# Start order, edge lists and last steps of a graph-attention and feed-forward kernel on one Trainium2 core

## The chip, the cores and the metric

The kernel runs on one core of one Trainium2 chip. The metric is the device time of one execution in microseconds; less is better. Engines are named as in the profile: PE is the tensor engine's matmul, PEld its weight load, DVE is VectorE, ACT is ScalarE, POOL is GpSimd, SP is SyncE, which here only issues DMAs. POOL issues the indirect DMAs (gathers and scatters of rows).

## What is computed

The input is x, 10,000 rows of 512 float32 values, and 2,500 edges (src, dst) sorted by dst. A first layer computes a graph attention: q, k, v are projections of the layer-normed rows, each edge has eight scores, which are softmaxed over the edges with the same dst, and the weighted sums of v go through Wo. Then come two layer norms around a small feed-forward layer, then a second feed-forward layer with quantised weights and activations. Cut to what matters:

```python
h = layernorm(x)
e = einsum('ehd,ehd->eh', (h @ Wk)[src], (h @ Wq)[dst]) / sqrt(64)
attn = softmax of e over the edges with the same dst
o = segment_sum(attn * (h @ Wv)[src], dst) @ Wo
u = layernorm(h + o) * g1 + b1_
f = relu(u @ W1 + b1) @ W2 + b2
x = x + layernorm(u + f) * g2 + b2_
x = x + bitlinear(round(relu(bitlinear(layernorm(x), w_up))), w_down)
```

A row with no edge ending in it (7,500 rows at least) has o = 0, so it needs no attention.

## The kernel before

Rows are worked in units of 256 (two tiles of 128 rows). There are 30 node units (rows that are the dst of no edge, listed on the chip) and 10 edge units of 256 edges each; the last edge of each run with one dst stands for its row. So there are 40 units in all. Each engine has its own instruction stream, written out by hand, and waits on semaphores.

**The row pipeline.** In step t unit t is gathered and normalised, unit t-1 goes through the first feed-forward layer, unit t-2 is normed and squared, unit t-3 goes through the quantised layer and unit t-4 is added up and scattered. `step` on each engine lists these stages in its order. On VectorE that is stage_A (statistics, L325, or L351 and L355 for an edge unit), stage_H (L438), aggregate, stage_E (L385), hidden_low (L444), x1_mean (L391), stage_G (L418 to L431, six small instructions that quantise the hidden values), stats_s (L361), stage_F1 (L396, the row maximum of the squares), aggregate_s, powers (L402 to L406), stage_D (L375). `gap(...)` calls between the stages place the attention's work. Steps run from -4 to 43.

**The attention** of edge unit i takes three steps (`m_body`). POOL gathers its rows (L872, four gathers of 128 rows), VectorE takes statistics (L482), POOL computes the scale (L879 to L884), ACT normalises (L699), PE transposes (L1073) and projects (L1088), ACT copies out (L710), POOL multiplies k and q (L889), PE adds up scores (L1096), VectorE runs the softmax as scans over the sorted edges (edge_exponents, edge_weights, edge_low), PE spreads the weights (L1119), VectorE weighs and scans the values (L524, L528) into `aT`. The last `m_body`, with i = 10, has only the work of unit 9 left. Its three steps are 26, 27 and 28; step 29 is the last node unit and step 30 the first edge unit.

**Start.** SP loads the edge lists, then Wk and Wq, then the destinations spread over 40 partitions, 14 small weights (`w_in`), Wv, and then stores the row table (L221) once VectorE has computed it. POOL fills constants and cuts them with `affine_select` (L780): the identity, a triangle, head masks. It counts these on `set_g` up to SET_G = 12; PE's first transpose (L927) of the edge lists and VectorE wait for all of them. POOL then gathers the first edge unit's rows. VectorE works through the lists (L239 to L277), where L273 and L277 build two one-hot arrays for the table of rows. PE adds up the weights for the quantised layer at L945 between projections. VectorE's weights_a waits for the 14 small weights.

**Edge lists.** `fill_rows` on POOL reads the row table at two index columns per edge unit (indirect DMAs, counted on `tg_s`) one iteration after the unit's own; `edge_rows` on VectorE (L309 to L320) turns all of them into gather and scatter indices of the edge units in step 29. POOL's gather of unit 30 waits for it (L834).

**Output product.** SP loads Wo after the last projection, and copies each edge unit's `aT` (L231) to a place from which PE multiplies it with Wo (edge_output, L1128), from step 29 on.

**End.** In steps 41 to 43 no new unit enters. POOL's `scatter_rows` waits for both halves of a unit's result (L845) and issues two scatters (L848).

Of the kernel before, what the change touches and what calls it, by code (L numbers as in the profile page):

```python
# [32 lines left out]
def gnn_ffn_kernel(nc, x, src, dst, Wq, Wk, Wv, Wo, ln1_g, ln1_b, ln2_g, ln2_b, W1, b1, W2, b2, w_up, w_down, out):  # L33
# [5 lines left out]
    E = src.shape[0]  # L39
# [19 lines left out]
    MLEN = 3  # L59
    M_ITERS = EDGE_UNITS  # L60
    NSTEP0 = MSTEP0 + MLEN * (M_ITERS + 1)
    SET_G = 12
    LO = 32
    HP = LO + H
    F_ITERS = (EDGE_UNITS - 2) // 2
# [9 lines left out]
    with es:  # L75
# [119 lines left out]
        @block.sync  # L195
        def _(sp):
            col = lambda v: v.rearrange("(k p) -> p k", p=P)
            mat = lambda m: m.rearrange("(k p) f -> p k f", p=P)
            row = lambda v: v.unsqueeze(0)

            sp.wait_ge(set_v, 1)
            for at, v, n in ((0, dst, E), (SRC_AT, src, E), (NXT_AT, dst[1:E], E - 1)):
                full = n // P
                sp.dma_start(in_i[at:at + full, :], v[0:full * P].rearrange("(t p) -> t p", p=P)).then_inc(l_in, 16)
                sp.dma_start(in_i[at + full:at + full + 1, 0:n - full * P], v[full * P:n].unsqueeze(0)).then_inc(l_in, 16)
            for t, v in ((wk_sb, Wk), (wq_sb, Wq)):
                sp.dma_start(t[:], mat(v)).then_inc(qkv_in, 16)
            sp.wait_ge(set_v, 2)
            sp.dma_start(dstrow_i[:, 1:E + 1], dst.partition_broadcast(HP)).then_inc(row_in, 16)
            for t, v in ((w1_sb, mat(W1)), (g2_bc, ln2_g.partition_broadcast(P)),  # L210
                         (bln2_bc, ln2_b.partition_broadcast(P)), (g1_col, col(ln1_g)), (bln1_col, col(ln1_b)),
                         (wd_raw, mat(w_down)), (wu_raw, w_up)):
                sp.dma_start(t[:], v, allow_slow_non_contiguous=True).then_inc(w_in, 16)
            for c in range(3):
                sp.dma_start(b1_col[c * FF:(c + 1) * FF, :], b1.rearrange("(p k) -> p k", k=1)).then_inc(w_in, 16)
                sp.dma_start(w2f[c * FF:(c + 1) * FF, :], W2[:, :]).then_inc(w_in, 16)
            sp.dma_start(w2f[3 * FF:, :], row(b2)).then_inc(w_in, 16)
            sp.dma_start(wv_sb[:], mat(Wv)).then_inc(wv_in, 16)

            sp.wait_ge(tab_s, 3)  # L220
            sp.dma_start(t_dram.rearrange("(t c) one -> t (c one)", c=P), table_i[:]).then_inc(tt_out, 16)  # L221
            sp.wait_ge(set_v, 10)
            sp.dma_start(w2e[3 * FF + 1:, :].bitcast(F32), w2lo[3 * FF:3 * FF + 1, :]).then_inc(blo_in, 16)

            sp.wait_ge(qk_pe, 4 * M_ITERS)
            sp.dma_start(wo_sb[:], mat(Wo)).then_inc(wo_in, 16)
            sp.wait_ge(sc_s, 4 * M_ITERS + 4)
            for k in range(EDGE_UNITS):
                if k > 1:
                    sp.wait_ge(o_pe, 2 * (k - 1))  # L230
                sp.dma_start(aC[k % 2], aT[:, :, k * ROWS + 1:(k + 1) * ROWS + 1]).then_inc(aC_s[k % 2], 16)  # L231

        @block.vector
        def _(dve):
# [211 lines left out]
            def step(q, par, k=None, gaps={}):  # L447
# [9 lines left out]
                else:  # L457
                    run(0, stage_A_edge, k)
                    run(0, aggregate, k)
                    run(4, stage_H)  # L460
                gap("A")
                run(2, stage_E)
                run(1, hidden_low)
                run(2, x1_mean)
                gap("E")
                for n in range(1, 6):
                    run(3, stage_G, n)
                gap("G6")
                gap("G7")
                run(3, stage_G, 6)  # L470
                run(1, stats_s)
                run(2, stage_F1)
                run(1, aggregate_s)
                powers(q, par, live)
                gap("F1")
                run(1, stage_D, 0)
                run(1, stage_D, 1)
# [110 lines left out]
            def m_body(h, r, first=False, last=False):  # L588
                i = 2 * h + r
                now = lambda f, *a: nothing if last else lambda: f(i, *a)  # L590
                before = lambda f, *a: nothing if first else lambda: f(i - 1, *a)
                seq = lambda *fs: lambda: [f() for f in fs]
                step(*m_step(h, r, 0), gaps={"E": now(edge_stats), "F1": before(edge_exponents)})
                step(*m_step(h, r, 1), gaps={"E": before(edge_weights), "F1": before(edge_low)})
                step(*m_step(h, r, 2), gaps={"stats": before(edge_weigh, 0), "A": before(edge_scan, 0),
                                             "E": seq(before(edge_weigh, 1), before(edge_weigh, 2),
                                                      before(edge_scan, 1), before(edge_scan, 2)),
                                             "G6": before(edge_weigh, 3), "G7": before(edge_scan, 3)})
# [8 lines left out]
                m_body(h, 1)  # L607
            m_body(M_ITERS // 2, 0, last=True)
            for t in range(NSTEP0, NODE_UNITS):
                step(*divmod(t, 2), gaps={"E": edge_rows if t == NODE_UNITS - 1 else nothing})  # L610
            for t in range(NODE_UNITS, NODE_UNITS + 4):
                step(*divmod(t, 2), k=t - NODE_UNITS)
            with dve.Fori(2, F_ITERS) as i:
# [149 lines left out]
        @block.gpsimd  # L763
        def _(pool):
            G = nc.gpsimd
            G.memset(ident[:], 0.0)
            G.memset(headsel[:], 0.0)
            G.memset(tri[:], 1.0)
            G.iota(iota_e[:], [[P, ETILES]], base=FREE, channel_multiplier=1, allow_small_or_imprecise_dtypes=True)
            G.iota(iota_t[:], [[1, P]], base=0, channel_multiplier=P, allow_small_or_imprecise_dtypes=True)  # L770
            G.iota(iota_c[:], [[1, P]], base=0, channel_multiplier=0, allow_small_or_imprecise_dtypes=True)
            G.iota(iota_n[:], [[P, NCOL]], base=0, channel_multiplier=1, allow_small_or_imprecise_dtypes=True)
            for t in hexp:
                last = G.memset(t, 1.0)
            last.then_inc(set_g, 1)
            done = iter(range(1, SET_G))

            def select(t, compare_op, fill, base, pattern, channel_multiplier):
# [2 lines left out]
                                channel_multiplier=channel_multiplier).then_inc(set_g, 1)  # L781

            select(ident[:], ALU.not_equal, 1.0, 0, [[-1, P]], 1)
            select(tri[:], ALU.is_gt, 0.0, 0, [[1, P]], -1)

            half = P // 2
# [55 lines left out]

            def scatter_rows(u):
                par = u % 2
                pool.wait_ge(res_s, 2 * u + 2)  # L845
                pool.nop(nofuse=True)
                for j in range(2):
                    G.indirect_dma_start(out[:, :], bass.IndirectOffsetOnAxis(ap=sct_i[:, 2 * u + j:2 * u + j + 1], axis=0),  # L848
                                         res[par][:, j, :], None, bounds_check=N - 1,
                                         oob_is_err=False).then_inc(odone[par], 16)  # L850
# [48 lines left out]
            def m_body(i):  # L899
# [6 lines left out]
                              "R": now(edge_scale)})  # L906
                step(t + 1, gaps={"R": following(gather_edges, 0, 3),
                                  "r3": now(edge_prod, 0)})
                step(t + 2, gaps={"r1": now(edge_prod, 1), "R": seq(following(gather_edges, 3, 4), before(fill_rows))})

            pool.wait_ge(idx_s, 3)
            gather_edges(0, 0, 4)
# [9 lines left out]
        def _(pe):  # L922
            T = nc.tensor
            def edge_lists():
                pe.wait_ge(set_g, SET_G)
                pe.wait_ge(idx_s, 2)
                T.transpose(TP[0][:, 0:IN_ROWS], in_f[:], ident[0:IN_ROWS, 0:IN_ROWS]).then_inc(idx_pe, 1)  # L927
                pe.wait_ge(idx_s, 6)
                pe.wait_ge(set_v, 3)
                T.matmul(TP[1][:, 0:ETILES], tri[:], islast[:], start=True, stop=True)  # L930
                T.matmul(TP[1][:, P:P + ETILES], ones[:], islast[:], start=True, stop=True).then_inc(idx_pe, 1)

            def node_lists():
                pe.wait_ge(hot_s, 2)
                for e in range(ETILES):
                    last = T.matmul(FB[0][0:TR, 0:P], hot_hi[:, e, :], hot_lo[:, e, :], start=(e == 0), stop=(e == ETILES - 1))
# [267 lines left out]
```

## Time and profile before

| | |
|---|---|
| Median of 3 runs | 724.55 us (724.22 to 725.35) |
| The profiled execution's own time | 726.71 us |
| Its span in the profile | 724.9 us |
| PE busy | 607.8 us, 84% |
| DVE busy | 609.3 us, 84% |
| POOL busy | 516.3 us, 71% |
| ACT busy | 436.0 us, 60% |
| DMA | 63.33 MB, mean 87 GB/s |

The span is the part of the execution that the profiler's records cover. Rows of the timeline give start, duration, engine, line of the kernel and shapes; a bracket at the end gives the idle time of the engine just before the row and what ended it. No bracket means that the engine did not wait.

### The profile page before, as it was taken

What the parts mean: (1) busy time and instruction counts of PE and PEld (TensorE: products, weight loads), DVE (VectorE), ACT (ScalarE), POOL (GpSimd) and SP (SyncE); (2) the same over time, 40 slices, a digit from 0 to 9 for tenths busy, and PEclk for the clock granted to TensorE, in tenths of its full rate; (3) what the DMA queues carried; (4) which work ended last, traced back from release to release, by engine and by line L of the source; (5) the groups of instructions that cost most, each with busy time, mean ns of one, the idle gap of its engine ahead of it and who ended that gap; (6) DMA issues with size and microseconds to landing.
All of it is one profiled execution on the core that took longest, in us unless ns stands there. A gap on an engine that the chain in (4) does not pass through costs nothing.

```text
span 724.9 us, 11801 instructions
## 1 busy us (share of the span) xinstructions
PE 607.8 (84%) x3238; PEld 438.3 (60%) x3238; DVE 609.3 (84%) x1619; ACT 436.0 (60%) x803; POOL 516.3 (71%) x645
## 2 busy tenths in 40 slices
PE   1599999988898989889889899889569999999520
PEld 0487776766676767668667777667345555555410
DVE  5635799799898998998998998988988999999861
ACT  0216585675775775875865856856566576675630
POOL 7236877778788787787787788686767777777541
PEclk9999998998998998998989989989779999999765
DMA  7313223132132132132232231113133323332111
GB/s 218 102 56 94 66 58 96 58 95 82 59 103 73 60 102 74 58 105 72 89 114 72 76 113 58 58 60 116 60 116 126 137 90 123 116 126 76 59 39 42
DMA packets 27048, 63.33 MB, mean 87 GB/s; under 512 B 6589, under 2 KB 11845, under 8 KB 26958
## 3 DMA queue, kind: packets, MB, share of 16 engines
q0 software_dynamic: 16640, 51.96, 22.5%
q1 hardware_dynamic: 10358, 10.84, 4.7%
q8 instruction: 15, 0.25, 0.1%
q14 instruction: 35, 0.29, 0.1%
HBM read 37.02 MB, written 21.01 MB: 80 GB/s over the span
## 4 chain that ended last, share of the span: by engine, by line
PE 39%; DVE 26%; issue 17%; ACT 8%; POOL 6%; DVEq 1%; DMA 1%; ACTq 0%; POOLq 0%
PE bank L1088 21%; PE bank L1011 4%; PE bank L993 4%; DVE sb L385 4%; DVE sb L438 3%; DVE sb L375 3%; ACT sb L644 2%; DVE sb L351 2%; DVE sb L361 2%; PE bank L1119 2%; PE bank L1031 2%; PE bank L1106 1%; ACT sb L699 1%; PE bank L1020 1%; DVE sb L528 1%
## 5 line engine op out<-in xcount | busy, mean ns | idle before, releaser
L1088 PE MATMUL bank<-sb 128*128 128x256 f32 x640 | 158.8, 406 | 0.7 <-ACT sb L704 0.7
L1088 PEld LDWEIGHTS bank<-sb 128*128 128x128 f32 x640 | 128.1, 205 | 21.2 <-ACT sb L704 1.1
L839 POOL DMA_INDIRECT sb<-in_x_dram,sb x80 | 88.5, 1106 | 29.4 <-issue 26.0
L848 POOL DMA_INDIRECT out_dram<-sb x80 | 83.3, 1042 | 33.2 <-issue 22.8
L809 POOL TENSOR_TENSOR sb<-sb 128x1024 f32<-128x1024 f32 x40 | 94.3, 2357 | 9.1 <-DVE sb L375 9.1
L637 ACT ACTIVATE sb<-sb 128x512 int16<-128x512 f32 x80 | 60.7, 805 | 64.0 <-POOL sb L825 64.0
L659 ACT ACTIVATE sb<-bank,sb 128x256 f32<-128x256 f32 x160 | 77.1, 562 | 23.1 <-PE bank L993 22.8
L1011 PE MATMUL bank<-sb 128*96 128x256 f32 x320 | 84.3, 409 | 0.7 <-issue 0.7
L814 POOL TENSOR_TENSOR sb<-sb 128x6 f32<-128x6 f32 x41 | 57.1, 1392 | 34.2 <-DVE sb L406 33.9
L438 DVE SCALAR_TENSOR_TENSOR sb<-bank,sb 128x512 f32<-128x512 f32 x80 | 55.9, 739 | 23.3 <-PE bank L1020 23.2
L1106 PE MATMUL bank<-sb 128*128 128x256 f32 x320 | 73.9, 384 | 0.0
L1128 PE MATMUL bank<-sb 128*128 128x512 f32 x160 | 73.2, 600 | 0.0
L1011 PEld LDWEIGHTS bank<-sb 128*96 128x96 f32 x320 | 51.8, 171 | 24.8 <-issue 10.3
L1106 PEld LDWEIGHTS bank<-sb 128*128 128x128 f32 x320 | 59.3, 190 | 10.2 <-issue 2.8
L629 ACT ACTIVATE sb<-sb 128x512 f32<-128x512 f32 x80 | 60.8, 807 | 4.9 <-POOL sb L802 3.8
L651 ACT ACTIVATE sb<-sb 128x512 f32<-128x512 f32 x80 | 56.8, 712 | 7.6 <-DVE sb L391 7.0
L385 DVE SCALAR_TENSOR_TENSOR sb<-sb 128x512 f32<-128x512 f32 x80 | 57.6, 756 | 1.9 <-issue 0.5
L872 POOL DMA_INDIRECT sb<-in_x_dram,sb x40 | 43.4, 1086 | 19.5 <-issue 11.3
L800 POOL TENSOR_TENSOR sb<-sb 128x2 f32<-128x2 f32 x40 | 35.9, 898 | 29.8 <-DVE sb L336 26.3
L375 DVE SCALAR_TENSOR_TENSOR sb<-bank,sb 128x512 f32<-128x512 f32 x80 | 56.2, 743 | 0.3
L710 ACT ACTIVATE sb<-bank 128x512 f32<-128x512 f32 x40 | 23.6, 589 | 53.9 <-PE bank L1088 53.9
L699 ACT ACTIVATE sb<-sb 128x512 f32<-128x512 f32 x40 | 29.3, 803 | 38.3 <-POOL sb L884 38.3
(188 smaller groups left out, 1241.2 us busy)
## 6 DMA issues: line engine op xcount, KB each, us to landing
sb<-sb SPq DMA_DIRECT2D x10, 512.0 KB, 3.3
sb<-in_x_dram,sb POOLq DMA_INDIRECT x120, 3.6
out_dram<-sb POOLq DMA_INDIRECT x80, 3.0
sb<-in_L_gnn_Wk_dram SPq DMA_DIRECT2D x1, 1024.0 KB, 5.7
sb<-in_L_gnn_Wq_dram SPq DMA_DIRECT2D x1, 1024.0 KB, 8.9
sb<-in_L_gnn_Wv_dram SPq DMA_DIRECT2D x1, 1024.0 KB, 6.3
sb<-in_L_gnn_Wo_dram SPq DMA_DIRECT2D x1, 1024.0 KB, 5.5
sb<-in_dst_dram SPq DMA_DIRECT2D x1, 390.6 KB
```

The lines of the kernel that those rows point to most:

```text
L375: V.scalar_tensor_tensor(sg[:, j, :], FB[j][:], mv2[par][:, j, 0:1], g2_bc[:], ALU.subtract, ALU.mult).then_inc(sg_s, 1)
L385: V.scalar_tensor_tensor(x1[par][:, j, :], sg[:, j, :], pwo[1 - par][:, j:j + 1], xb[par][:, j, :], ALU.mult, ALU.add, accum_out=xsum[par] ...
L438: V.scalar_tensor_tensor(res[par][:, j, :], FB[j][:], rs2[par][:, j:j + 1], x1[par][:, j, :], ALU.mult, ALU.add).then_inc(res_s, 1)
L629: A.activation(xn[:, j, :], rows[:, j, :], ACT.Identity, bias=Rm[par][:, j:j + 1], scale=R[par][:, j:j + 1]).then_inc(xn_s, 1)
L659: A.activation(uT[:, k, :], TP[k // 2][:, (k % 2) * ROWS:(k % 2 + 1) * ROWS], ACT.Identity, bias=bln1_col[:, k:k + 1], scale=g1_col[:, k:k ...
L809: G.tensor_tensor(xb[par][:], xin[par][:], bc_rows(bln2_bc, 2), ALU.add).then_inc(xb_s, 1)
L839: G.indirect_dma_start(xin[par][:, j, :], None, x[:, :], bass.IndirectOffsetOnAxis(ap=rows_i[:, 2 * u + j:2 * u + j + 1], axis=0)).then_in ...
L848: G.indirect_dma_start(out[:, :], bass.IndirectOffsetOnAxis(ap=sct_i[:, 2 * u + j:2 * u + j + 1], axis=0), res[par][:, j, :], None, bounds ...
L1011: last = T.matmul(SMZ[0:3 * FF, 0:ROWS], w1g[:, k, :, :].rearrange("p c f -> p (c f)"), uT[:, k, :], start=(k == 0), stop=(k == KC - 1))
L1088: last = T.matmul(EB[m % 2][:, side * ROWS:(side + 1) * ROWS], w[:, k, m * P:(m + 1) * P], hT[:, side, k, :], start=(k == 0), stop=(k == K ...
L1106: last = T.matmul(EB[r][:, mm * ROWS:(mm + 1) * ROWS], wv_sb[:, k, m * P:(m + 1) * P], hT[:, 0, k, :], start=(k == 0), stop=(k == KC - 1))
L1128: last = T.matmul(EB[j][:], aC[par][:, c, j * P:(j + 1) * P], wo_sb[:, c, :], start=(c == 0), stop=(c == KC - 1))
```

## The change

- SP: Wq is loaded only when the first edge unit's four gathers have landed (`egl` 64), and with it everything behind it on SP: the spread destinations, the small weights, Wv, and the table's store.
- POOL: the identity is zeroed and cut first. SET_G is 13. PE's first transpose waits for two counts, the triangle product for four, and node_lists for all.
- VectorE: `edge_rows` moves from step 29 (gap E) to step 27 (gap F1, behind `edge_low` and ahead of stage_D). POOL's `fill_rows` for unit i moves to iteration i from iteration i + 1.
- SP: the copy of unit k of `aT` waits for the scans of unit k, not of all units.
- VectorE, steps 41 to 43: stage_F1 and powers come ahead of stage_G.
- POOL: each half of a unit is scattered when its own half of the result is done.

```diff
@@ SP
-            for t, v in ((wk_sb, Wk), (wq_sb, Wq)):
-                sp.dma_start(t[:], mat(v)).then_inc(qkv_in, 16)
+            sp.dma_start(wk_sb[:], mat(Wk)).then_inc(qkv_in, 16)
+            sp.wait_ge(egl, 64)
+            sp.dma_start(wq_sb[:], mat(Wq)).then_inc(qkv_in, 16)
...
-            sp.wait_ge(sc_s, 4 * M_ITERS + 4)
             for k in range(EDGE_UNITS):
                 if k > 1:
                     sp.wait_ge(o_pe, 2 * (k - 1))
+                sp.wait_ge(sc_s, 4 * k + 8)
@@ VectorE, step
                 gap("A")
+                drain = isinstance(num(q, par), int) and num(q, par) > UNITS
                 run(2, stage_E)
                 run(1, hidden_low)
                 run(2, x1_mean)
                 gap("E")
+                if drain:
+                    run(2, stage_F1)
+                    powers(q, par, live)
                 for n in range(1, 6):
                     run(3, stage_G, n)
...
                 run(1, stats_s)
-                run(2, stage_F1)
-                run(1, aggregate_s)
-                powers(q, par, live)
+                if not drain:
+                    run(2, stage_F1)
+                    run(1, aggregate_s)
+                    powers(q, par, live)
@@ VectorE, m_body and the steps after it
-                step(*m_step(h, r, 1), gaps={"E": before(edge_weights), "F1": before(edge_low)})
+                step(*m_step(h, r, 1), gaps={"E": before(edge_weights),
+                                             "F1": seq(before(edge_low), edge_rows if last else nothing)})
...
-                step(*divmod(t, 2), gaps={"E": edge_rows if t == NODE_UNITS - 1 else nothing})
+                step(*divmod(t, 2))
@@ POOL
-            G.memset(ident[:], 0.0)
-            G.memset(headsel[:], 0.0)
-            G.memset(tri[:], 1.0)
+            G.memset(ident[:], 0.0).then_inc(set_g, 1)
...
-            for t in hexp:
-                last = G.memset(t, 1.0)
-            last.then_inc(set_g, 1)
...
             select(ident[:], ALU.not_equal, 1.0, 0, [[-1, P]], 1)
+            G.memset(headsel[:], 0.0)
+            G.memset(tri[:], 1.0)
+            for t in hexp:
+                last = G.memset(t, 1.0)
+            last.then_inc(set_g, 1)
+            next(done)
             select(tri[:], ALU.is_gt, 0.0, 0, [[1, P]], -1)
...
-                pool.wait_ge(res_s, 2 * u + 2)
-                pool.nop(nofuse=True)
                 for j in range(2):
+                    pool.wait_ge(res_s, 2 * u + 1 + j)
+                    pool.nop(nofuse=True)
...
-                step(t + 2, gaps={... "R": seq(following(gather_edges, 3, 4), before(fill_rows))})
+                step(t + 2, gaps={... "R": seq(following(gather_edges, 3, 4), now(fill_rows))})
@@ PE
-                pe.wait_ge(set_g, SET_G)
+                pe.wait_ge(set_g, 2)
                 pe.wait_ge(idx_s, 2)
                 T.transpose(TP[0][:, 0:IN_ROWS], in_f[:], ident[0:IN_ROWS, 0:IN_ROWS]).then_inc(idx_pe, 1)
+                pe.wait_ge(set_g, 4)
...
             def node_lists():
+                pe.wait_ge(set_g, SET_G)
```

## Rows read from the trace of the kernel before

**Rows 1.** The page, its part on engines: busy time and share of the span.

```profile
PE 607.8 (84%) x3238; PEld 438.3 (60%) x3238; DVE 609.3 (84%) x1619; ACT 436.0 (60%) x803; POOL 516.3 (71%) x645
```

**Rows 2.** The timeline, 0 to 45 us: start us, us, engine, line.

```profile
4.90 0.22 DVE L239 CAST sb<-sb 84x128 f32<-84x128 int32 x1 [2.45 <-DMA sb<-in_dst_dram]
...
8.42 0.40 PE L927 MATMUL bank<-sb 84*128 84x84 f32 x1 [8.42 <-POOL sb L795]
...
10.08 1.18 POOL L872 DMA_INDIRECT sb<-in_x_dram,sb  x1 [1.72 <-DVE sb L247]
...
12.78 1.80 DVE L273 TENSOR_TENSOR sb<-sb 128x1580 bf16<-128x1580 f32 x1
12.84 2.57 POOL L872 DMA_INDIRECT sb<-in_x_dram,sb  x1 [0.31 <-issue]
...
14.71 2.82 DVE L277 TENSOR_TENSOR sb<-sb 128x2560 bf16<-128x2560 f32 x1
...
15.71 2.64 POOL L872 DMA_INDIRECT sb<-in_x_dram,sb  x1 [0.30 <-issue]
...
21.95 2.47 DVE L482 BATCH_NORM_STATS2 sb<-sb 128x6 f32<-128x512 f32 x4 [4.42 <-DMA sb<-in_x_dram,sb]
...
33.09 9.08 PE L1088 MATMUL bank<-sb 128*128 128x256 f32 x32 [0.69 <-ACT sb L704]
```

**Rows 3.** Landing: POOL's eight L872 gathers of 0 to 60 us, and the page's Wq load.

```profile
DMA to landing us min/median/max: 3.3/5.1/7.6
...
sb<-in_L_gnn_Wq_dram SPq DMA_DIRECT2D x1, 1024.0 KB, 8.9
```

**Rows 4.** The timeline of SP's queue: Wq, and the last load of the start.

```profile
3.67 0.51 SPq L207 DMA_DIRECT2D sb<-in_L_gnn_Wq_dram  x1
...
17.98 0.38 SPq L218 DMA_DIRECT2D sb<-in_L_gnn_Wv_dram  x1
```

**Rows 5.** The timeline, 40 to 60 us: PE's weight sums and a product on POOL.

```profile
42.01 0.28 PE L945 MATMUL bank<-sb 128*128 128x2 f32 x2
...
46.56 0.72 POOL L889 TENSOR_TENSOR sb<-sb 128x256 f32<-128x256 f32 x1 [1.82 <-ACT sb L710]
```

**Rows 6.** The timeline of steps 27 to 30.

```profile
519.36 0.61 PE L1020 MATMUL bank<-sb 32*128 32x512 bf16 x2 [4.88 <-DVE sb L375]
...
540.84 4.31 PE L1128 MATMUL bank<-sb 128*128 128x512 f32 x8
...
541.75 0.17 DVE L311 TENSOR_TENSOR sb<-sb 128x20 int32<-128x20 int32 x1
...
542.62 0.17 DVE L320 TENSOR_TENSOR sb<-sb 128x20 int32<-128x20 int32 x1
...
545.38 0.23 DVE L418 SCALAR_TENSOR_TENSOR sb<-bank,sb 128x64 f32<-128x64 f32 x1 [2.59 <-PE bank L978]
...
551.23 1.40 DVE L351 SCALAR_TENSOR_TENSOR sb<-bank,sb 128x512 f32<-128x512 f32 x2
```

**Rows 7.** The timeline from step 41 to the last scatter.

```profile
698.83 0.23 DVE L418 SCALAR_TENSOR_TENSOR sb<-bank,sb 128x64 f32<-128x64 f32 x1 [1.03 <-PE bank L978]
...
699.56 0.19 ACT L651 ACTIVATION_READ_ACCUMULATOR sb<-sb 128x1 f32 x1
...
700.32 1.21 DVE L396 TENSOR_REDUCE sb<-sb 128x2 f32<-128x1024 f32 x1
...
700.86 0.27 ACT L665 ACTIVATE sb<-bank 64x128 bf16<-64x128 int16 x1 [1.11 <-PE bank L1001]
...
704.07 1.52 ACT L637 ACTIVATE sb<-sb 128x512 int16<-128x512 f32 x2 [2.94 <-POOL sb L825]
...
711.36 1.41 DVE L438 SCALAR_TENSOR_TENSOR sb<-bank,sb 128x512 f32<-128x512 f32 x2 [1.51 <-PE bank L1020]
...
713.63 0.97 POOL L848 DMA_INDIRECT out_dram<-sb  x1 [6.42 <-DVE sb L438]
714.90 0.97 POOL L848 DMA_INDIRECT out_dram<-sb  x1 [0.30 <-issue]
```

More of the change, by code:

```diff
@@ L61, in gnn_ffn_kernel @@
     NSTEP0 = MSTEP0 + MLEN * (M_ITERS + 1)
-    SET_G = 12
+    SET_G = 13
     LO = 32
@@ L908, in m_body @@
                                   "r3": now(edge_prod, 0)})
-                step(t + 2, gaps={"r1": now(edge_prod, 1), "R": seq(following(gather_edges, 3, 4), before(fill_rows))})
+                step(t + 2, gaps={"r1": now(edge_prod, 1), "R": seq(following(gather_edges, 3, 4), now(fill_rows))})
             pool.wait_ge(idx_s, 3)
```

## The prediction

> **What bounds it now.** I read the page first: PE and DVE are both busy 84% of the span [rows 1], so neither average decides, and each of the change's places has to be read in its own stretch. Then the timeline of the start [rows 2]. The edge lists are in at 4.90 (VectorE's cast L239), but PE's transpose L927 begins at 8.42 and its bracket names POOL's last set-up instruction, L795: PE waits for all twelve counts of the set-up, which ends just before, near 8.4. POOL's own gathers (L872) run from 10.08 to 18.35, and VectorE can start on them (L482) at 21.95. From there PE is fed, and L1088 at 33.09 runs on almost without a gap. Then the two stretches that the change touches later: the last attention steps [rows 6] and the drain [rows 7].
>
> **The start: gain 3.2.** PE now waits for two set-up steps, done before 3 by POOL's short instructions, so the lists' arrival decides. L239 ends at 5.12 and L927 can start some 0.04 later, at 5.16 instead of 8.42: 3.26 earlier [rows 2]. VectorE's list work moves by the same amount; its wait for the whole set-up is met near 8.4, about when it gets there, so L273 begins near 9.5 and L277 near 11.45, ending near 14.3. POOL does the same set-up work in another order, ends it again near 8.4, and only then reaches the gathers. So their start gains far less than 3.26: it comes 0.3 to 0.86 after 8.4, that is at 8.7 to 9.25, instead of at 10.08. (0.3 is the idle time ahead of a gather that waits for nothing, as in the bracket of the one at 12.84 [rows 2]; 0.86 is what lies between an instruction's end and an indirect DMA that waited for it, from 712.77 to 713.63 [rows 7].)
>
> How long do four gathers take? Undisturbed one takes 0.97 to 1.18 (the last one of rows 7, the first of rows 2) with 0.3 ahead of it; but the one that began at 12.84, inside VectorE's L273 (12.78 to 14.58), took 2.57 and ended 0.83 after L273, and the next, begun at 15.71 inside L277 (to 17.53), ended 0.82 after that [rows 2]. I read this as: a gather that begins during such a VectorE instruction starts its work when that one ends. After: first gather from about 8.8 to 9.8; second begins in L273 and ends near 11.3 + 0.83 = 12.15; third begins in L277 and ends near 14.3 + 0.82 = 15.1; fourth 15.4 to 16.35. It hardly matters whether the first begins at 8.7 or 9.25. Before, the last gather landed 3.58 after its issue ended (18.35 to 21.93), among the weights. With the queue of weights held back, the least distance from issue to landing, 3.3 with about 0.95 of issue in it, is the nearest row [rows 3]: 2.35. So L482 starts near 18.7 instead of 21.95: gain 3.2. Bounds: only the 3.58 stays, gain 2.0; the first gather also is caught by L273, 1.3 less, gain 2.0; both, 0.75; no gather is held up, issue ends near 13.7 and the gain is 5.9. Statistics, normalisation, transposes and projections follow L482 one from another, so what L482 gains PE gains.
>
> The Trainium skill, page "SBUF — State Buffer", section "Who interferes with whom", infers that tensor_tensor takes only the read side of the port pair that VectorE shares with GpSimd, and so does not hold up descriptor generation. Rows 2 speak against it here: the two long gathers end 0.83 and 0.82 behind two tensor_tensors. By that page the two long gathers would have another cause, and the time would be that of rival 2.
>
> **Weights behind the gathers: 0.** SP's list from Wq on took from 3.67 to 18.36, 14.7 [rows 4]. It now starts at about 18.75 and ends by 33.4. Wq is the first: even at the 8.9 that it took to land [rows 3] it is there at 27.7, and PE wants it at 33.09 - 3.2 = 29.9 [rows 2]. The other weights (14 loads) land by about 35.5, if the last needs the gathers' 2.35; PE wants their sums (L945) at 42.01 - 3.2 = 38.8 [rows 5], and two short VectorE reductions stand between, taken at 1 us: cover 2.3. Wv is wanted only behind all of L1088's first runs. What gives cover is PE's run of L1088; without it each microsecond of lateness would cost one.
>
> **Table fills one iteration earlier: 0.** `fill_rows` adds two indirect DMAs in iteration 0, 2 x 1.27 = 2.5 by the nearest rows [rows 7], behind a wait for the table's store. POOL idles 1.82 just there, ahead of L889 [rows 5], so that product is some 0.7 late; the next product on POOL waits several us for PE, so it is hidden. The store sits behind all weights on SP: issued near 33.6, landed by about 40; POOL asks for it near 41.5. Later iterations have as many fills as before, and step 28 has two fewer, where POOL waited for VectorE anyway.
>
> **Edge lists from step 29 to step 27: costs 1.0.** They are eight VectorE instructions from 541.75 to 542.79, 1.04 in all [rows 6]. In step 29 VectorE then idles 2.59 for PE (L418), which runs L1128 without a gap; and the gather that waited for them feeds L351 at 551.23, which shows no idle time. So they cost nothing there and removing them frees nothing. In step 27 they go ahead of `stage_D`; PE's L1020 at 519.36 had idled 4.88 for just that stage's instruction, L375 [rows 6]. The chain runs through VectorE there, and 1.04 goes onto it. Bounds 0 and 1.1; I take 1.0. A gain from the earlier gather is excluded by L351's row.
>
> **Copies per unit: 0.** L1128 at 540.84 has no bracket, so the first copy was not awaited; its wait now ends sooner, and from the third on `o_pe` decides as before. 1 MB moves into the time of Wo's load; the gather landing then is needed some 3 us later.
>
> **The drain: gain 1.1.** In step 41 L396 begins at 700.32, behind `stage_G` of unit 38, although ACT's second square, ended with its accumulator read at 699.75, is all that it needs [rows 7]. First in line it begins at 699.79: 0.53 sooner, and POOL's powers and ACT's quantisation (L637 at 704.07) follow. Next late is unit 38: L396's 1.21 and two short `powers` instructions put the start of its `stage_G`, L418, from 698.83 to about 701.3, 2.45 later; its eviction L665, which stands ahead of L637 on ACT, then ends at 701.13 + 2.45 = 703.6 and L637 begins there. Gain 0.5; bounds 0 and 0.53. Scatter by halves: the first half of L438 ends at 712.11 instead of 712.77 for both. The first scatter follows its data by 0.86, the second follows the first by 1.27, with perhaps 0.2 more for its own wait: 0.4 to 0.65, I take 0.6. Elsewhere the scatters are not on the chain.
>
> **Sum:** -3.2 + 1.0 - 0.5 - 0.6 = -3.3. The profiled execution took 726.71 with a span of 724.9; it would be 723.4. The median of the three runs is 724.55, 2.2 below that one; the same difference gives 721.3.
>
> **Rivals.** Two tenths of a per cent, about what a measurement of this kernel can tell from no change, is 1.45.
> 1. The gathers land no sooner than before, or the first is caught too: start 0.75 to 2.0, net -0.9 to -2.1, 722.4 to 723.7. For it: landing was as slow as 7.6 from issue [rows 3]. Against: after Wk nothing else loads. 14%.
> 2. VectorE holds no gather back, and it was the weights in the DMA engines that stretched two of them: start 5.9, net -6.0, 718.5. For it: those gathers were issued while weights were loading. Against: the 0.83 and 0.82. 8%.
> 3. The 1.0 in step 27 is taken up somewhere, as PE, ACT or POOL turn out to be late at L375 too: net -4.3, 720.3. For it: VectorE's 84% [rows 1] say that the chain leaves it in parts of the span. Against: PE's 4.88. 10%.
> 4. The other side: the late weights become the wait. If SP's list and the loads land not at 35.5 but after 41.1, PE stands at L945 for more than the 3.3 won; the point of decision is a landing at 37.8 (38.8 less the 1 of VectorE), from which each microsecond costs one. At 43 it would be 5.2 later and the net +1.9, 726.5. For it: these loads are many and small, and wait behind Wq. Against: before, all of them were issued beside Wk and the gathers, 2 MB more, in the same 14.7. 5%.
> 5. The change does not act at the start, since the gathers end no earlier behind POOL's set-up and VectorE's long instructions: start 0, net -0.1, 724.4. 3%.
>
> The forecast has 60%, with 720.3 to 722.4 as its own range (it holds the bounds of the drain, 0.4 of the landing, and the runs' own spread, 724.22 to 725.35). The range 719.2 to 723.7 leaves out rivals 2, 4 and 5 and some of the edges. Faster by over 1.45 is the forecast, rivals 2 and 3 and part of rival 1: 0.80; within 1.45: 0.15; slower 0.05.
>
> **What would show it.** Right: L927 near 5.2; first L872 near 8.8 and the last ended near 16.4, two of them stretched; L482 near 18.7; first L1088 near 29.9 and no idle time at L945; PE's wait for L375 in step 27 near 5.9; L396 begins before L418 in step 41; the last two scatters 1.3 apart, starting 0.86 after the first half. Wrong: PE idle at L1088 or L945 in the first 45 us; four gathers of 1 us; the distance from PE's last edge transposition to the end unchanged.

## The result: 0.9% faster, more than forecast

| | before | after |
|---|---|---|
| Median of 10 runs each | 724.99 us (720.93 to 728.27) | 718.11 us (715.71 to 720.47) |
| Ratio | | 0.9905, 95% interval 0.9882 to 0.9928 |
| The profiled execution's own time | 726.71 us | 720.47 us |
| Its span | 724.9 us | 718.7 us |
| PE / DVE busy | 607.8 / 609.3 us | 602.2 / 611.5 us |
| Mean granted clock of PE | 0.916 | 0.926 |

The time fell by 6.9 us, beyond the low end of the range (719.2). The direction was right, the size was not. Of the figures on record rival 2's, 718.5, lies nearest, but by luck: its mechanism is refuted below. A repetition of the changed kernel gave 719.13 (6 runs) against 725.86 (17 runs), 0.9887 [0.9852, 0.9921]. All kernels below are compared with the kernel before on the same chip. One execution of the kernel before in the last group (729.85 us) was in a slower state and is left out of the ratios.

The timeline of the start, after, answers to [rows 2, 4]:

```profile
5.09 0.22 DVE L240 CAST sb<-sb 84x128 f32<-84x128 int32 x1 [2.64 <-DMA sb<-in_dst_dram]
...
5.46 0.38 PE L935 MATMUL bank<-sb 84*128 84x84 f32 x1 [5.46 <-DVE sb L240]
...
8.86 1.18 POOL L880 DMA_INDIRECT sb<-in_x_dram,sb  x1 [0.61 <-issue]
9.74 1.80 DVE L274 TENSOR_TENSOR sb<-sb 128x1580 bf16<-128x1580 f32 x1
10.34 2.04 POOL L880 DMA_INDIRECT sb<-in_x_dram,sb  x1 [0.30 <-issue]
11.67 2.83 DVE L278 TENSOR_TENSOR sb<-sb 128x2560 bf16<-128x2560 f32 x1
12.69 2.63 POOL L880 DMA_INDIRECT sb<-in_x_dram,sb  x1 [0.30 <-issue]
...
15.62 0.95 POOL L880 DMA_INDIRECT sb<-in_x_dram,sb  x1 [0.30 <-issue]
...
19.12 0.39 SPq L208 DMA_DIRECT2D sb<-in_L_gnn_Wq_dram  x1
19.12 2.47 DVE L488 BATCH_NORM_STATS2 sb<-sb 128x6 f32<-128x512 f32 x4 [4.63 <-DMA sb<-in_x_dram,sb]
...
30.26 3.35 PE L1098 MATMUL bank<-sb 128*128 128x256 f32 x7 [0.69 <-ACT sb L711]
...
39.50 0.28 PE L955 MATMUL bank<-sb 128*128 128x2 f32 x2
```

The start went as forecast, row by row: PE's transpose at 5.46 (forecast 5.2), the first gather at 8.86 (8.8), the second and third stretched and ending 0.84 and 0.82 after L274 and L278, the last ended at 16.57 (16.35), statistics at 19.12 (18.7), PE's first run of L1098, before L1088, at 30.26 (29.9). Against [rows 2] that is 2.83 sooner. PE's weight sums, L955, show no idle time, as forecast. Wq, issued at 19.12, took 5.5 us to land in place of 8.9 [rows 3].

The table's fills now stand in iteration 0 on POOL, and the product behind them shows no idle time. It begins 1.77 sooner than in [rows 5], where the start alone would make it 2.83, so the fills make it 1.06 late (forecast 0.7):

```profile
42.55 0.99 POOL L904 DMA_INDIRECT sb<-t_table,sb  x1 [0.30 <-issue]
43.84 0.94 POOL L904 DMA_INDIRECT sb<-t_table,sb  x1 [0.30 <-issue]
44.79 0.74 POOL L897 TENSOR_TENSOR sb<-sb 128x256 f32<-128x256 f32 x1
```

The timeline of step 27 after, where the edge lists now are (to [rows 6]):

```profile
511.43 0.18 DVE L312 TENSOR_TENSOR sb<-sb 128x20 int32<-128x20 int32 x1
...
512.30 0.17 DVE L321 TENSOR_TENSOR sb<-sb 128x20 int32<-128x20 int32 x1
512.39 1.40 DVE L376 SCALAR_TENSOR_TENSOR sb<-bank,sb 128x512 f32<-128x512 f32 x2
...
513.94 0.61 PE L1030 MATMUL bank<-sb 32*128 32x512 bf16 x2 [5.84 <-DVE sb L376]
```

They are the eight instructions ahead of L376, and PE's wait for it is 5.84 where it was 4.88: 0.96 more, as forecast. The end (to [rows 7]):

```profile
694.32 1.22 DVE L397 TENSOR_REDUCE sb<-sb 128x2 f32<-128x1024 f32 x1 [2.05 <-ACT sb L658]
...
695.73 0.23 DVE L419 SCALAR_TENSOR_TENSOR sb<-bank,sb 128x64 f32<-128x64 f32 x1
...
697.77 0.27 ACT L672 ACTIVATE sb<-bank 64x128 bf16<-64x128 int16 x1 [3.48 <-PE bank L1011]
698.09 1.52 ACT L644 ACTIVATE sb<-sb 128x512 int16<-128x512 f32 x2
...
705.38 1.41 DVE L439 SCALAR_TENSOR_TENSOR sb<-bank,sb 128x512 f32<-128x512 f32 x2 [1.51 <-PE bank L1030]
707.94 0.97 POOL L856 DMA_INDIRECT out_dram<-sb  x1 [5.17 <-issue]
709.21 0.97 POOL L856 DMA_INDIRECT out_dram<-sb  x1 [0.30 <-issue]
```

The row maximum, L397, comes first and ACT's L644 starts behind the late eviction L672, as the drain part of the prediction said. But the first of the last scatters begins 2.56 after L439's start; before it was 2.27 [rows 7]: later, not 0.6 sooner.

**Where the 6.2 of the two profiled executions lies.** VectorE's row maximum (L396, after L397) runs once a step; its start in each step, after less before, tells where time is won. The distance from one start to that of step n is called the length at n below.

| start of the row maximum in step | 2 | 18 | 23 | 25 | 26 | 28 | 40 | 41 | end of span |
|---|---|---|---|---|---|---|---|---|---|
| after less before, us | -2.49 | -2.22 | -3.56 | -3.55 | -6.37 | -5.43 | -5.46 | -6.00 | -6.22 |

The lengths at 28 (+0.95, edge lists) and 41 (-0.54, drain) are in the forecast. Those at 19 to 23 (-1.34 together) and at 26 (16.46 us before, 13.64 after: -2.82) are in none of its terms. The windows of two stretches there show what differs. Before (busy time and count of PE, PEld, DVE, ACT, POOL, then PE's granted clock, DMA share, GB/s):

```profile
430.00:450.00 20.00, 20.00 (x110) 15.82 (x108) 16.27 (x47) 12.11 (x23) 15.52 (x19) 0.93 0.27 87
470.00:490.00 20.00, 18.15 (x86) 13.09 (x84) 16.31 (x42) 11.22 (x21) 16.45 (x21) 0.83 0.17 54
```

After:

```profile
430.00:450.00 20.00, 19.48 (x109) 14.85 (x107) 18.68 (x52) 11.73 (x23) 17.27 (x23) 1.00 0.24 79
470.00:490.00 20.00, 17.99 (x107) 14.06 (x108) 17.16 (x47) 13.56 (x26) 16.89 (x21) 1.00 0.43 139
```

A mean of 0.83 over 20 us is a stretch at 1.2 GHz among 2.4 GHz; PE's matmuls of L1088 begin 0.43 apart in such a stretch and 0.22 apart outside it. Before, such a stretch falls into almost every attention iteration of three steps. The page's slices show it too, before:

```profile
PEclk9999998998998998998989989989779999999765
```

and after, where seven nines stand ahead of the two sevens of the last attention steps:

```profile
PEclk9999998998998998998989999999779999999765
```

Three steps with such a stretch took 51.1 us before (lengths at 21 to 23: 16.31 + 17.55 + 17.23), three without one 48.5 after (at 23 to 25: 15.58 + 16.28 + 16.60), and the length at 26 differs by 2.8: so a stretch costs 2.6 to 2.8 us. The first of these comparisons sets other steps side by side; over the same steps, 21 to 23, the change took 49.2, since it is 0.5 longer at 21.
### The profile page after: what moved, and what is told of

Read it like the earlier page. It is cut to its first block, busy times and chain, and to the rows that moved or that the text cites. A ratio compares the mean times of both kernels' runs of the same rounds, so it can differ in the third digit from the quotient of the medians.

```text
span 718.7 us, 11850 instructions
## 1 busy us (share of the span) xinstructions
PE 602.2 (84%) x3238; PEld 434.3 (60%) x3238; DVE 611.5 (85%) x1619; ACT 435.0 (61%) x803; POOL 515.6 (72%) x645
## 4 chain that ended last, share of the span: by engine, by line
PE 37%; DVE 26%; issue 18%; ACT 9%; POOL 7%; DVEq 1%; DMA 0%; ACTq 0%; POOLq 0%
PE bank L1098 20%; PE bank L1021 4%; DVE sb L386 4%; DVE sb L439 3%; PE bank L1003 3%; DVE sb L376 3%; ACT sb L651 2%; DVE sb L352 2%; DVE sb L362 2%; PE bank L1129 2%; PE bank L1041 2%; PE bank L1116 1%; ACT sb L706 1%; ACT sb L644 1%; PE bank L1030 1%
## 5 line engine op out<-in xcount | busy, mean ns | idle before, releaser
L1098 PE MATMUL bank<-sb 128*128 128x256 f32 x640 | 156.6, 402 | 0.7 <-ACT sb L711 0.7
L1098 PEld LDWEIGHTS bank<-sb 128*128 128x128 f32 x640 | 126.4, 202 | 20.4 <-ACT sb L711 1.1
L644 ACT ACTIVATE sb<-sb 128x512 int16<-128x512 f32 x80 | 60.7, 806 | 66.4 <-POOL sb L833 66.4
L439 DVE SCALAR_TENSOR_TENSOR sb<-bank,sb 128x512 f32<-128x512 f32 x80 | 55.9, 739 | 19.4 <-PE bank L1030 19.4
L1116 PEld LDWEIGHTS bank<-sb 128*128 128x128 f32 x320 | 59.3, 190 | 10.2 <-issue 2.8
L636 ACT ACTIVATE sb<-sb 128x512 f32<-128x512 f32 x80 | 60.8, 807 | 5.1 <-POOL sb L810 4.1
L658 ACT ACTIVATE sb<-sb 128x512 f32<-128x512 f32 x80 | 56.8, 711 | 7.4 <-DVE sb L392 7.0
L376 DVE SCALAR_TENSOR_TENSOR sb<-bank,sb 128x512 f32<-128x512 f32 x80 | 56.2, 743 | 0.3
L362 DVE BATCH_NORM_STATS2 sb<-bank 128x6 f32<-128x512 f32 x80 | 51.5, 687 | 0.3 <-PE bank L1047 0.3
```

The costliest lines, as they stand in the source:

```text
L376: V.scalar_tensor_tensor(sg[:, j, :], FB[j][:], mv2[par][:, j, 0:1], g2_bc[:], ALU.subtract, ALU.mult).then_inc(sg_s, 1)
L439: V.scalar_tensor_tensor(res[par][:, j, :], FB[j][:], rs2[par][:, j:j + 1], x1[par][:, j, :], ALU.mult, ALU.add).then_inc(res_s, 1)
L644: A.activation(qi[:, j, :], x1[par][:, j, :], ACT.Identity, bias=Kb[par][:, j:j + 1], scale=K[par][:, j:j + 1]).then_inc(qm_s, 1)
L1098: last = T.matmul(EB[m % 2][:, side * ROWS:(side + 1) * ROWS], w[:, k, m * P:(m + 1) * P], hT[:, side, k, :], start=(k == 0), stop=(k == K ...
L1116: last = T.matmul(EB[r][:, mm * ROWS:(mm + 1) * ROWS], wv_sb[:, k, m * P:(m + 1) * P], hT[:, 0, k, :], start=(k == 0), stop=(k == KC - 1))
```

## The experiments

Ratios are with the kernel before of the same group of runs, with 95% intervals. "Low" is the time at the lower clock level in a run, worked out as above.

**The start alone, and all the rest alone.** The diff's parts for SP's Wq wait, the identity and SET_G; and the diff without them.

> Only the start: SP's order with the wait for the gathers, and the identity first. Parts that add: -2.8 (ratio 0.996), L482's counterpart near 19.1. If the shift of the whole program moves low-clock stretches off the work, -5 to -7 (0.992) with the start alone.

> Everything but the start. Parts that add: +1.0 - 0.5 - 0.6 = -0.1 (ratio 1.000). If a part that I costed at nothing (copies per unit, fills one iteration earlier) carries the missing gain: -3 to -4 (0.995).

Measured: start alone 721.58 (6 runs), 0.9927 [0.9901, 0.9953], -5.3 us, low 115 to 122, as in the kernel before; again in a later group 721.17 (6 runs), 0.9909 [0.9874, 0.9943], -6.6, low 115 to 121 in all runs but one. The rest alone 722.75 (12 runs), 0.9945 [0.9922, 0.9969], -4.0, low 104 to 111. So the start is worth more than its forecast 3.2 and more than the 2.83 of the two profiles, and the rest, forecast at -0.1, is worth 4.0. Both had to be explained.

> The start alone, measured again, since the first time gave -5.3 (1.9 either way) where the traces read -2.8. The chain alone: ratio 0.996. If moving the whole program by 2.8 also changes where low-clock stretches fall on average: 0.992 to 0.993 again.

**Single parts of the rest.**

```diff
# fills_only: POOL
-  step(t + 2, gaps={... before(fill_rows)})
+  step(t + 2, gaps={... now(fill_rows)})
# fills_lists: the same, and edge_rows in step 27
# halves_only: POOL's scatter_rows waits for each half
# copies_only: SP's copies wait per unit
```

> Only fill_rows one iteration earlier. Chain alone: 0 (ratio 1.000), clock 0.916 to 0.921. If the fills' place is what changes the clock: -4 (0.9945), clock near 0.926, step 26 13.6 long.

> The fills and the edge lists in step 27. Chain alone: +1.0 over fills_only. If the longer wait of TensorE in step 27 also keeps it at the low level longer in step 29 (in the run with the lists back in step 29 that step was 1.4 shorter): +2.4 over fills_only.

> Only the scatter by halves (in all 40 units). Chain alone: -0.6 in the drain, nothing before (ratio 0.999), mean granted clock as before, 0.916 to 0.921. If this part is what keeps low-clock stretches off the attention iterations of steps 21 to 26: -4 (0.9945), clock near 0.926, step 26 13.6 long instead of 16.5.

> Only the copies' waits per unit. Both theories: 0 (ratio 1.000), clock as before, since the copies first move in step 26. A third theory, that the earlier copies let something start sooner: a gain of 1 or more.

| kernel | median (runs) | ratio | low |
|---|---|---|---|
| fills early | 721.95 (10) | 0.9937 [0.9908, 0.9967] | 105 to 109 |
| fills early, lists in step 27 | 724.73 (12) | 0.9977 [0.9951, 1.0004] | 108 to 113 |
| scatter by halves | 726.7 (12) | 0.9986 [0.9958, 1.0013] | 120 to 128, one run 101 |
| copies per unit | 726.09 (12) | 1.0 [0.9972, 1.0028] | 121 to 122 |

The kernel before took 727.18 (33 runs) beside them. The whole surprise of the rest is in the fills, -4.6, the one part costed at nothing; the edge lists take 2.8 of it back; the copies show nothing, as forecast, within 2 us either way. For the halves the time is inconclusive, but the trace is not: their first scatter begins 1.61 after L438 where it was 2.27, 0.66 sooner, as forecast.

**What the fills do.** Their own place (the rows above) hides them. But from step 18 on the trace differs. POOL's two row gathers there, before:

```profile
357.45 1.44 POOL L839 DMA_INDIRECT sb<-in_x_dram,sb  x1 [0.59 <-issue]
359.19 0.95 POOL L839 DMA_INDIRECT sb<-in_x_dram,sb  x1 [0.30 <-issue]
```

With the fills early alone:

```profile
355.42 1.44 POOL L839 DMA_INDIRECT sb<-in_x_dram,sb  x1 [0.59 <-issue]
358.48 1.15 POOL L839 DMA_INDIRECT sb<-in_x_dram,sb  x1 [1.63 <-issue]
```

POOL stands 1.33 longer between them, for nothing that the profile shows. All six kernels with early fills do this, and none of the other twelve has it (in held_gather and start_held the memset stands there instead). In the changed kernel the length at 19 is then 18.24 in place of 17.68, at 21 16.81 in place of 16.31, and the low stretches that before fell behind steps 21 and 24 are absent. Does the pause cause that, or something else in the fills? The next kernel is the one before with a pause of the same size at the same place and nothing of the change:

```diff
                 for j in range(2):
+                    if u == 19 and j == 1:
+                        G.memset(spare[:], 0.0)
                     G.indirect_dma_start(xin[par][:, j, :], None, x[:, :],
```

> The kernel before with one added instruction: POOL fills an unused buffer for about 1.2 us between the two gathers of unit 19, in step 18, where the kernels with early fills show POOL idle 1.63 instead of 0.30. If that single pause, through the clock, is what the early fills gained: step 19 0.5 longer, step 26 13.6 instead of 16.5, mean clock near 0.926, ratio near 0.994 (-4.5). If the fills gain in another way: ratio 1.000 to 1.001, clock 0.916 to 0.921.

```profile
358.41 1.43 POOL L842 DMA_INDIRECT sb<-in_x_dram,sb  x1 [0.59 <-issue]
359.84 1.19 POOL L841 MEMSET sb<- 128x1280 f32 x1
361.20 1.42 POOL L842 DMA_INDIRECT sb<-in_x_dram,sb  x1 [0.17 <-issue]
```

Measured: 722.79 (8 runs) against 727.28 (13), 0.9939 [0.9919, 0.9959], -4.4, low 104 to 108. Its length at 26 is 13.64 as after the change, and its windows of the two stretches read

```profile
430.00:450.00 20.00, 20.00 (x116) 15.76 (x116) 18.52 (x52) 12.15 (x24) 16.72 (x22) 1.00 0.30 102
470.00:490.00 20.00, 17.98 (x104) 13.43 (x104) 18.77 (x50) 12.73 (x24) 17.15 (x21) 1.00 0.27 85
```

Added work that does nothing gains what the early fills gain. A pause of that size at that place is enough for the whole gain of the fills, by way of PE's clock. The length at 26 alone is no proof of it: start_again, start_late_3 and weights_behind have 13.65 there without any pause, and low 114 to 115 in those executions. What only the kernels with the pause show is that the stretch in steps 21 to 23 is absent too, and low totals of 113 or less in every run.

**Is it any pause?** The same memset in step 22 (`u == 23`):

> The same pause as in held_gather (1.2 us of POOL between two gathers), but in step 22 (unit 23) in place of step 18. Theory A (a pause of this size on POOL breaks the pattern wherever it falls): -4.4, as in held_gather, with a low-clock total of 104 to 111 us. Theory B (it is the place against the stretches that decides): smaller, about 0 to -2.7, or a loss of up to 1.2. Theory C (the pause itself costs, and held_gather won by its spare buffer, not by its place): -4.4 with a low-clock stretch gone before step 22.

Measured: 727.86 (12 runs) against 727.06 (29), 1.0018 [0.9986, 1.005], low 121 to 125 in all but one run. Theory A falls, B holds, and C falls too, as the spare buffer alone gains nothing. In this trace the pause was taken up: the length at 22 is 17.83 in place of 17.55, at 23 16.94 in place of 17.23, and the stretches stay.

**The start's excess.** I took it for the clock as well: a kernel that is shifted as a whole against the low stretches. Two kernels delay the first gathers by a memset on POOL and change nothing else:

```diff
             pool.wait_ge(idx_s, 3)
+            G.memset(spare[:], 0.0)    # spare: 128 x 1280, or 128 x 3200
             gather_edges(0, 0, 4)
```

> The kernel before with one POOL memset of an unused buffer (about 1.2 us) ahead of the first four edge gathers. Chain: the first gather starts 1.2 later, the next two are again caught by the two long VectorE instructions, the last ends about 1.2 later, so the statistics behind them start near 23.1 in place of 21.95. Theory A (what moves the start moves the end by the same amount): total +1.2. Theory B (a shift of all steps against PE's low-clock stretches changes how many of these fall in, each worth about 2.7): the total differs from +1.2 by more than 1.5, up or down, or the other delay of this group does. A gives no low-clock total other than that of before (114 to 122 us).

> The kernel before with one longer POOL memset of an unused buffer (about 3 us) ahead of the first four edge gathers. Chain: issue of the gathers ends near 20.9 in place of 18.35, statistics near 24.5, +2.5. Theory A: total +2.5. Theory B: total off from +2.5 by more than 1.5 here or in the run with the shorter delay; if it is below, the low-clock total is below 114 us; if both delays come out at their chain value, the excess of the start's own gain (2.5 to 3.8) is not explained by the shift alone.

Measured: 724.05 (12 runs), 0.9957 [0.9932, 0.9983], -3.1; and 727.47 (12 runs), 0.9996 [0.9978, 1.0014], -0.3 (+0.4 in medians); low 118 to 128 in all runs but one of each. With the shorter delay later gathers gave an earlier end. The totals leave the expected chain values, but the low-clock total stays, which speaks against B; the chain values were wrong. The start of the first of the two, whose first gather begins only 0.45 later than before:

```profile
10.53 1.18 POOL L873 DMA_INDIRECT sb<-in_x_dram,sb  x1 [0.18 <-issue]
12.01 0.97 POOL L873 DMA_INDIRECT sb<-in_x_dram,sb  x1 [0.30 <-issue]
13.29 0.95 POOL L873 DMA_INDIRECT sb<-in_x_dram,sb  x1 [0.30 <-issue]
13.44 1.80 DVE L274 TENSOR_TENSOR sb<-sb 128x1580 bf16<-128x1580 f32 x1
14.54 1.52 POOL L873 DMA_INDIRECT sb<-in_x_dram,sb  x1 [0.30 <-issue]
...
21.44 2.47 DVE L483 BATCH_NORM_STATS2 sb<-sb 128x6 f32<-128x512 f32 x4 [3.25 <-DMA sb<-in_x_dram,sb]
```

The third gather begins 0.15 before L274 and escapes it; the fourth is caught and ends 0.82 after L274. So the issue ends at 16.06, sooner than the 18.35 before. That led me to read the start of the first statistics in every profile:

| kernels | start of the first statistics, us | from the end of the last gather's issue to it |
|---|---|---|
| start of before (8 profiles: before, held_gather, held_other, fills_only, fills_lists, copies_only, halves_only, rest_only) | 21.95, 23.35, 24.07, 24.25, 23.94, 24.02, 23.91, 21.66 | 3.3 to 5.9 |
| start_late_1, start_late_3 | 21.44, 22.52 | 5.4, 4.8 |
| identity_first | 21.28 | 4.8 |
| weights_behind | 20.73 | 2.4 |
| both parts of the start (6 profiles) | 18.95 to 19.25 | 2.5 to 2.8 |

With the weights loading beside them, the gathers of the very same instructions land anywhere between 3.3 and 5.9 us after their issue, six times in eight at 5.0 or more; with the weights held back always within 2.8. The profile that the prediction rests on had one of the two early landings. Against the median of the eight, 23.9, the change's start gains 4.8, not 2.8, start_late_1 gains 2.5 (measured 3.1) and start_late_3 1.4 (measured 0.3, interval of the change in time -1.6 to +1.0). If all of the 4.8 reached the end, 0.5 to 1.8 of the 5.3 and 6.6 measured would stay unexplained, within the intervals of those runs.

Whether all of it reaches the end isn't shown. PE's first run of L1088 (32 matmuls) takes 8.8 to 9.6 in thirteen of the eighteen profiles, since its first 8 to 11 matmuls begin 0.43 apart as in a stretch at the lower level, though the granted clock reads 1.00 there. In the other five it takes 7.2; one of them is copies_only, which up to step 26 does just what the kernel before does:

```profile
35.16 7.17 PE L1088 MATMUL bank<-sb 128*128 128x256 f32 x32 [0.69 <-ACT sb L704]
```

So it reached the row maximum of step 2 at 92.13, hardly later than the 91.94 of the profile before, though its gathers landed 2 us later. At that point the median of the eight profiles with the start of before is 92.2 and that of the six with both parts 89.4, 2.8 apart (the means are 3.7 apart). One profile of each kernel can't tell how often the first run is short, so the landing is a likely cause of the start's excess and not a shown one.

> Only SP's order (Wq and all behind it wait for the gathers), identity last as before. One look at the start: the gathers begin at 10.1 as before, two of them stretched to 2.6 if VectorE's instructions are the cause, none if the weights in the DMA engines are; the landing distance falls to 3.4 or less; VectorE's first statistics near 20.8 (-1.2).

> Only the set-up order, all weights issued at once as before. One look at the start: the gathers begin near 8.9 and end near 16.6, the last lands among the weights as before, 3.6 behind its issue: VectorE's first statistics near 20.2 (-1.8). The two parts then add to more than 2.8 only if they help each other.

Each part of the start alone, one run each, which says little of the time: 722.66 and 725.88. In weights_behind only Wq's wait is kept, POOL's gathers begin at 10.08 as before and two are still stretched to 2.57 and 2.64, with no weight loading beside them; only the landing is quicker. In identity_first the gathers end at 16.50 and land 4.8 later, among the weights. Each needs the other: one saves issue time, the other landing time.

**Do start and pause add up?** Both parts of the start with the pause of held_gather:

> The kernel before with the two parts of the start (-5.3 and -6.6 measured) and the pause of held_gather (-4.4 measured). If the gains come from different low-clock stretches: about -10, near 717. If both gain by freeing the same ones: -2.8 of the chain and one time the 4.4, about -7, near 720. The first gives a low-clock total under 104 us, the second 104 to 111.

Measured: 717.99 (6 runs), 0.986 [0.9835, 0.9885], -10.2 by the ratio and -9.1 in medians, low 105 to 107. The sum is that of the first theory (near 717), the low total that of the second: both fit if the start gains apart from the low stretches and only the pause gains by them.

**The change without its one loss.** All of the change, but `edge_rows` back in step 29:

> The changed kernel once more. If the parts add up as the two traces read (start -2.8, edge lists +1.0, drain -1.1: -3.0) and the other 3 us of the two profiled executions are low-clock stretches that fell elsewhere by chance, the ratio comes nearer to 0.996 (-3.0). If something systematic gives the rest, it stays near 0.9905 (-6.9).

> The changed kernel with the edge lists back in step 29; fills stay early. Reading of the trace: step 28's L396 counterpart comes 1.0 sooner after step 27's than in the changed kernel and nothing is lost in step 29, so 1.0 faster than the changed kernel. The other theory, that the lists in step 27 let something start sooner: equal or slower.

Measured: 713.86 (6 runs, 712.65 to 716.3), 0.9838 [0.981, 0.9865], -11.8 against the kernel before and -5.3 in medians against the changed kernel in the same group of runs; low 98 to 104, where the changed kernel had 106 to 111. This version beats both. The window from the row maximum of step 28 to that of step 29, after the change (columns as above):

```profile
527.18:542.76 15.58, 12.27 (x54) 7.72 (x55) 11.16 (x32) 7.41 (x14) 9.88 (x12) 0.70 0.21 67
```

and here, where VectorE does the lists in step 29:

```profile
521.24:535.41 14.17, 10.87 (x54) 6.96 (x55) 11.82 (x41) 7.21 (x13) 8.48 (x11) 0.76 0.09 23
```

It holds 15.58 x 0.30 x 2 = 9.3 us at the low level after, 14.17 x 0.24 x 2 = 6.8 here, and is 1.41 shorter with the lists in it. With the 0.95 at 28 (18.32 and 17.37) that makes 2.4 of the 5.3. But only the 0.95 can be put down to the lists' place: fills_only, with the lists in step 29 and the fills early too, shows 15.58 at 29 like the changed kernel, and held_gather, with the lists there as well, 14.15. Two larger differences of these executions lie in code that the two share: 2.5 ahead of step 2, 2.2 of it the short first run of L1097 (7.2 in place of 9.4), and 1.9 at 5 (17.69 and 15.76), another stretch that is absent. Both are found in copies_only as well (7.2 and 15.80), so they come without the lists' move. In the six runs of each kernel the low totals still lie wholly apart, so what brings the rest of the 5.3 stays open.

## Why the prediction was off

- **Start, 3.2:** the mechanism held row by row; the size did not: measured 5.3 and 6.6. The term sets a landing of 3.58 against 2.35. The 2.35 was near (2.5 to 2.8); the 3.58, one row of one execution, is mostly above 5, which makes 4.8 at the first statistics. How much of that reaches the end isn't shown, as the first run of L1088 takes 7.2 or about 9 from one execution to the next, a term that the prediction didn't have. The bound, "only the 3.58 stays", had the same error in it.
- **Rival 2** (the weights, not VectorE, stretch the gathers) is refuted: stretched gathers ended 0.82 to 0.84 after L274 and L278 in the changed kernel, and were just as long in weights_behind without any weight beside them. The Trainium skill, page "SBUF — State Buffer", section "Who interferes with whom", which would not have a tensor_tensor hold them up, differs from the measurement here, and the measurement decides.
- **Weights behind, 0:** right. Rival 4 did not come: no idle time at L955, and Wq landed faster than before (5.5 against 8.9).
- **Table fills one iteration earlier, 0:** this is the step that failed. "So it is hidden" held for the place where they were put (the product there was 1.06 late, with no loss behind it) and was taken for the whole price. Their effect is a pause of 1.33 in step 18, 300 us later, and through PE's clock -4.4 to -4.6. The prediction had no term at all for stretches at the lower level, though the page's clock row showed a lower granted clock again and again; in a kernel whose iterations almost all contain one, some 2.7 us are at stake in each.
- **Edge lists, 1.0:** the chain paid 0.95 as forecast (rival 3 is refuted: PE's wait grew by 0.96), but the total paid 2.8 with the fills (fills_only to fills_lists) and 5.3 in the whole change. In both pairs the low total is higher with the lists in step 27 (108 to 113 against 105 to 109, 106 to 111 against 98 to 104). That the move causes these stretches wasn't shown, and the profiles put only the 0.95 at its place.
- **Copies, 0:** nothing measured, within 2 us either way.
- **Drain:** L397 0.54 sooner, forecast 0.53. Halves: 0.66 sooner alone, forecast 0.6; with the early fills the last scatter of the kernel begins 0.95 later (3.22 after L438 in fills_only, 2.27 before), so both together give +0.3. From the start of the last L439 to the end of the span it is 13.34 after and 13.57 before, 0.2 less and not 0.6. What holds POOL there isn't shown, as in step 18.
- **The sum:** start -4.8, fills -4.4, lists +2.8, drain -0.5, halves and the late scatter -0.2: -7.1, measured -6.9 and -8.2. This adds up values found afterwards, with the start's 4.8 taken in full, so its fit is no proof of the parts. The range was too narrow also because the runs' own spread (720.93 to 728.27 in ten) is wider than the three runs shown.

## What to carry to other kernels

Landing times beside a large load are a distribution: read them from several executions before one is put into a sum, and hold big loads back while small urgent gathers are under way. Where PE's clock falls once in each iteration, a change that merely shifts one engine by a microsecond can free or bring such a stretch, worth 2.7 us here, so an edit that is "hidden" is not yet free of effect, and parts have to be timed alone and then left out if they lose: the version without the moved edge lists was 5.3 us better than the whole change. That a low stretch comes or goes by chance too (copies_only has none at step 5, where the kernel before has one) is a reason to compare many runs and not two profiles.

## What the runs showed of the hardware

- A gather's issue on POOL that begins inside a VectorE tensor_tensor of 1.8 or 2.8 us ends 0.82 to 0.84 after it; one that began 0.15 or 0.88 before it took its usual 0.95 or 1.18.
- Indirect DMAs that come one iteration earlier bring a pause of 1.33 us at a gather in step 18 and 0.95 at the last scatter, at the same instructions in all six kernels that have them early. The cause stays open.
- The first 8 to 11 matmuls of PE's first long run begin 0.43 us apart in thirteen of eighteen profiles and 0.22 apart in five, while the granted clock reads 1.00 in all of them.
- The same kernel in unchanged conditions has 105 to 128 us at the lower clock level from run to run, and takes 718.99 to 729.55 (28 runs); a useless 1.2 us memset at the right place takes 4.4 us off the kernel and at another place nothing.
